# Spreading the extra edges of a graph layer with one product a half instead of two

**Profile.** The page is one execution under the profiler, slowest core; times in us unless marked ns, Lnnn a source line. Parts: engine busy times, 40 slices in busy tenths (PEclk is TensorE's granted clock), DMA queues, the critical chain, the costliest instruction groups (busy, mean ns, idle before and its releaser), DMA issues.

```text
span 2483.8 us, 30307 instructions
## 1 busy us (share of the span) xinstructions
PE 1735.5 (70%) x9426; PEld 1414.2 (57%) x9426; DVE 1831.9 (74%) x3472; ACT 1497.2 (60%) x3164; POOL 1381.7 (56%) x688
## 2 busy tenths in 40 slices
PE   7999999999999999999999999998400000000000
PEld 6788888888888888888888888886200000000000
DVE  7846777877787777777777777777587777676666
ACT  4343555555555555555555545554499998888877
POOL 5034556556656555555555555556496565665654
PEclk9999999999999999999999999999655555555555
DMA  5467888888988898888898888888999999999998
GB/s 192 146 229 213 257 271 268 270 248 273 275 275 252 269 280 252 273 266 264 259 272 266 273 270 256 260 267 246 373 425 426 426 426 426 426 420 411 418 414 351
DMA packets 125251, 750.32 MB, mean 302 GB/s; under 512 B 20777, under 2 KB 20777, under 8 KB 65694
## 3 DMA queue, kind: packets, MB, share of 16 engines
q1 hardware_dynamic: 71422, 615.82, 66.2%
q0 software_dynamic: 53664, 132.51, 20.9%
HBM read 512.70 MB, written 246.22 MB: 306 GB/s over the span
## 4 chain that ended last, share of the span: by engine, by line
PE 62%; DMA 15%; ACT 12%; DVE 6%; POOL 3%; issue 2%; SPq 0%; DVEq 0%; ACTq 0%; POOLq 0%
PE pd L609 13%; PE pd L607 13%; PE pd L608 13%; DMA out<-hx 5%; ACT hx L992 4%; ACT hx L982 4%; DMA hx<-h_scratch 3%; PE px L712 3%; PE pz L712 3%; PE pz L713 3%; PE pz L714 3%; PE px L713 3%; PE px L714 3%; DMA out<-h_out 2%; DMA h_out<-h_scratch 2%
## 5 line engine op out<-in xcount | busy, mean ns | idle before, releaser
L607 PE MATMUL pd<-wc_hi,x_hi 128*128 128x512 f32 x1564 | 626.4, 400 | 17.8 <-DVE wc_lo L1032 15.2
L843 ACT ACTIVATE h_out<-pd 128x512 f32<-128x512 f32 x391 | 233.7, 598 | 636.7 <-PE pd L609 636.3
L609 PE MATMUL pd<-wc_hi,x_lo 128*128 128x512 f32 x1564 | 613.4, 392 | 0.0
L608 PE MATMUL pd<-wc_lo,x_hi 128*128 128x512 f32 x1564 | 611.5, 391 | 0.0
L1513 POOL DMA_INDIRECT h_scratch<-zz,si x156 | 299.5, 1920 | 451.5 <-ACT zz L890 234.0
L1538 POOL TENSOR_TENSOR hx<-hx,scale_b 128x2560 f32<-128x2560 f32 (+1 forms) x72 | 338.1, 4708 | 192.5 <-DMA hx<-h_scratch 192.5
L607 PEld LDWEIGHTS pd<-wc_hi,x_hi 128*128 128x128 f32 x1564 | 294.6, 188 | 76.3 <-issue 16.2
L609 PEld LDWEIGHTS pd<-wc_hi,x_lo 128*128 128x128 f32 x1564 | 294.4, 188 | 64.0
L608 PEld LDWEIGHTS pd<-wc_lo,x_hi 128*128 128x128 f32 x1564 | 295.3, 189 | 58.0
L1462 POOL DMA_INDIRECT xn<-x,gi x156 | 279.3, 1790 | 47.7 <-issue 43.1
L835 ACT ACTIVATE x_hi<-raw 128x640 fp32r<-128x640 f32 (+1 forms) x316 | 227.4, 724 | 52.2 <-DMA raw<-xT_whole 52.1
(11 more groups left out here) (267 smaller groups left out, 3519.6 us busy)
## 6 DMA issues: line engine op xcount, KB each, us to landing
raw<-xT_whole SPq DMA_DIRECT2D x78, 1280.0 KB, 7.8
h_scratch<-h_out SPq DMA_DIRECT2D x78, 1280.0 KB, 11.3
hx<-x SPq DMA_DIRECT2D x78, 1280.0 KB, 20.7
hs<-h_scratch SPq DMA_DIRECT2D x76, 1280.0 KB, 7.3
hx<-h_scratch SPq DMA_DIRECT2D x59, 1280.0 KB, 15.4
out<-hx SPq DMA_DIRECT2D x59, 1280.0 KB, 18.1
h_out<-h_scratch SPq DMA_DIRECT2D x18, 1280.0 KB, 15.4
out<-h_out SPq DMA_DIRECT2D x18, 1280.0 KB, 18.6
```

Source lines behind the costliest of these rows:

```text
L607: pe.matmul(pd[i][0:n, :], hi, wc["hi"][:, kc, :], start=kc == 0, stop=False)
L608: pe.matmul(pd[i][0:n, :], hi, wc["lo"][:, kc, :], start=False, stop=False)
L609: last = pe.matmul(pd[i][0:n, :], lo, wc["hi"][:, kc, :], start=False, stop=kc == KC - 1)
L843: act.activation(h_out[0:n, b, t, :], pd[(b + t) % 2][0:n, :], ACT.Copy).then_inc(s_ev, 1)
```

**Starting point.**

| what | before |
|---|---|
| median time | 2482.3 us |
| profiled execution, its own time | 2485.49 us |
| its span in the trace | 2483.8 us |
| TensorE (PE) busy | 1735.5 us, 70% |
| VectorE (DVE) busy | 1831.9 us, 74% |
| ScalarE (ACT) busy | 1497.2 us, 60% |
| GpSimd (POOL) busy | 1381.7 us, 56% |
| chain that ended last, by engine | PE 62%, DMA 15%, ACT 12%, DVE 6% |

**Task.**

```python
summed = segment_sum(x[src], dst, num_segments=n)
cnt = segment_sum(ones(E), dst, num_segments=n)
aggr = summed / maximum(cnt, 1.0)[:, None]
h = aggr @ W_l.T + b_l + x @ W_r.T
h_norm = (h - mean(h, 0)) * rsqrt(var(h, 0) + 1e-5) * gamma + beta
x = layernorm(x + relu(h_norm))
```

**Change tried.** The list of at most 128 extras of a pair becomes two lists of at most 64, one for each half, in partitions 0 to 63 and 64 to 127 of `xe`. For each half the high parts of its 64 rows stand in its own partitions of `xs[:, h]` and the low parts in the other 64, and `spread` is built so that both stacks go to the same rows. So one product of 512 columns per half adds both. The copy to the high part, the subtraction to the low part and the comparison that builds `spread` are issued in pieces of 64 partitions. The ranking of extras in the setup is done for each half by itself. An input with over 64 extras in a half takes the general branch.

```diff
+XL = P // 2
...
-        xe_hi = sr("xe_hi", [P, D], F32R)
-        xe_lo = sr("xe_lo", [P, D], F32R)
+        xs = sr("xs", [P, 2, D], F32R)
...
+        def list_of(h):
+            return slice(h * XL, (h + 1) * XL)
...
             def rank_extras():
                 pe.wait_ge(s_member, 1)
-                for j in range(2):
-                    pe.matmul(banks[1][j][0:EB, 0:HALF], tri[0:EB, 0:EB], half(b2["member"], j), start=True, stop=False)
-                    last = pe.matmul(banks[1][j][0:EB, 0:HALF], ones_b[0:EB, 0:EB], half(b2["sofar"], j),
-                                     start=False, stop=True)
+                for h in range(2):
+                    for j in range(2):
+                        pe.matmul(banks[1 + h][j][0:EB, 0:HALF], tri[0:EB, 0:EB], half(b2[f"member{h}"], j),
+                                  start=True, stop=False)
+                        last = pe.matmul(banks[1 + h][j][0:EB, 0:HALF], ones_b[0:EB, 0:EB], half(b2[f"sofar{h}"], j),
+                                         start=False, stop=True)
...
             def spread_extras(u, h):
+                pe.wait_ge(s_xel, 2 * u + h + 1)
                 if h == 0:
-                    pe.wait_ge(s_xel, u + 1)
                     pe.wait_ge(s_spread, u + 1)
                 if u > 0:
                     pe.wait_ge(s_d, 2 * u + h - 1)
-                to = spread[:, h * P:(h + 1) * P]
-                pe.matmul(spread_to[h][:], to, xe_hi[:], start=True, stop=False)
-                pe.matmul(spread_to[h][:], to, xe_lo[:], start=False, stop=True).then_inc(s_e, 1)
+                pe.matmul(spread_to[h][:], spread[:, h * P:(h + 1) * P], xs[:, h, :], start=True, stop=True).then_inc(s_e, 1)
...
-                act.activation(xe_hi[:], xe[:], ACT.Copy).then_inc(s_xeh, 1)
+                for h in range(2):
+                    act.activation(xs[list_of(h), h, :], xe[list_of(h), :], ACT.Copy).then_inc(s_xeh, 1)
...
-            link(dve.tensor_tensor(va, va, vb, ALU.add))
-            link(dve.scalar_tensor_tensor(b2["member"][a], code, 1.0, va, ALU.is_equal, ALU.mult))
+            dve.memset(b2["sofar1"][a, 0:1, :], 0.0)
+            dve.scalar_tensor_tensor(b2["member0"][a], code, 1.0, va, ALU.is_equal, ALU.mult)
+            link(dve.scalar_tensor_tensor(b2["member1"][a], code, 1.0, vb, ALU.is_equal, ALU.mult))
             for w in range(1, WIN):
-                link(dve.tensor_tensor(b2["sofar"][a, w], b2["sofar"][a, w - 1], b2["member"][a, w - 1], ALU.add))
+                dve.tensor_tensor(b2["sofar0"][a, w], b2["sofar0"][a, w - 1], b2["member0"][a, w - 1], ALU.add)
+                link(dve.tensor_tensor(b2["sofar1"][a, w], b2["sofar1"][a, w - 1], b2["member1"][a, w - 1], ALU.add))
...
             def extras_low(u):
-                dve.wait_ge(s_xeh, u + 1)
-                dve.tensor_tensor(xe_lo[:], xe[:], xe_hi[:].bitcast(F32), ALU.subtract).then_inc(s_xel, 1)
                 if u > 0:
                     dve.wait_ge(s_e, 2 * u)
-                dve.tensor_scalar(spread[:], iota1_f[:], ct[:, u % 4, 17:18], None, ALU.is_equal).then_inc(s_spread, 1)
+                for h in range(2):
+                    dve.wait_ge(s_xeh, 2 * u + h + 1)
+                    dve.tensor_tensor(xs[list_of(1 - h), h, :], xe[list_of(h), :], xs[list_of(h), h, :].bitcast(F32),
+                                      ALU.subtract).then_inc(s_xel, 1)
+                for h in range(2):
+                    cols = slice(h * P, (h + 1) * P)
+                    for to in range(2):
+                        last = dve.tensor_scalar(spread[list_of(to), cols], iota1_f[list_of(h), cols],
+                                                 ct[list_of(h), u % 4, 17:18], None, ALU.is_equal)
+                last.then_inc(s_spread, 1)
...
                         if u >= 1:
-                            pool.wait_ge(s_xel, u)
+                            pool.wait_ge(s_xel, 2 * u)
```

More of the change, by code:

```diff
@@ L174, in bass_sage_batchnorm_residual_layernorm_kernel @@
         e2 = {n: s0(f"e2_{n}", [P, WIN, U], F32) for n in ("a", "b", "c", "d", "srel", "act", "loop")}
-        b2 = {n: s0(f"b2_{n}", [P, WIN, U], BF16) for n in ("slot", "member", "sofar")}
+        b2 = {n: s0(f"b2_{n}", [P, WIN, U], BF16) for n in ("slot", "member0", "member1", "sofar0")}
+        b2["sofar1"] = got[:, 6].rearrange("p w u -> p (w u)").bitcast(BF16)[:, 0:WIN * U].rearrange("p (w u) -> p w u", w=WIN)
         seen = got[:, 1:3].rearrange("p a w u -> p (a w) u")[:, 0:HOTS]
@@ L1025, in _ @@
             dve.memset(valsx[:, :, :, 3:4], 0.0)
-            dve.memset(b2["sofar"][:, 0:1, :], 0.0)
+            dve.memset(b2["sofar0"][:, 0:1, :], 0.0)
             dve.wait_ge(s_wl_in, 16)
@@ L1142, in _ @@
                 lot = slice(j * WIN // 2, (j + 1) * WIN // 2)
-                last = dve.scalar_tensor_tensor(vb[:, lot].rearrange("p w u -> p (w u)"), banks[1][j][a, 0:HALF], 1.0,
-                                                b2["member"][a, lot].rearrange("p w u -> p (w u)"), ALU.add, ALU.mult)
+                for h, v in enumerate((vb, vc)):
+                    last = dve.scalar_tensor_tensor(v[:, lot].rearrange("p w u -> p (w u)"), banks[1 + h][j][a, 0:HALF],
+                                                    1.0 + h * XL, b2[f"member{h}"][a, lot].rearrange("p w u -> p (w u)"),
+                                                    ALU.add, ALU.mult)
             link(last)
-            dve.tensor_copy(xr[a].rearrange("p u w -> p w u"), vb)
-            link(dve.tensor_reduce(cov[a, 1:2], vb, AX.XY, ALU.max))
+            dve.tensor_tensor(xr[a].rearrange("p u w -> p w u"), vb, vc, ALU.add)
+            link(dve.scalar_tensor_tensor(va, vb, float(XL), vc, ALU.add, ALU.max))
+            link(dve.tensor_reduce(cov[a, 1:2], va, AX.XY, ALU.max))
             link(dve.tensor_scalar(cov[a, 1:2], cov[a, 1:2], float(P), None, ALU.is_gt))
```

**Effect.** The kernel needs nearly the same time, 0.4% more.

The kernel after takes 2495.19 us (median of 19 runs, 2487.95 to 2502.13) beside 2485.56 us before on the same chips: ratio 1.004, 95% interval 1.0032 to 1.0048. It is slower, by about 10 us. The profiled execution has a span of 2493.5 us.

A forecast was written before the change was run, and what follows sets the result against it. The prediction took TensorE to bound the kernel between 300 and 1700 us. From 2482 us it took off 35 us and added back 8 us, giving 2455 us; it predicted 2454 us, range 2443 to 2474 us.

The forecast's parts named there:

- TensorE sets the pace, and a product costs 0.22 to 0.23 us of it: Between 300 and 1700 us TensorE bounds the kernel; a 512-column float32 product takes 0.22 to 0.23 us of its stream.
- The saving is about 35 us: One spreading product fewer in each half, two for each of 78 pairs, 156 in all: about 35 us less.
- VectorE gets some 1.2 us more work a turn: Two subtractions of 0.69 us and four comparisons of 0.2 to 0.25 us add some 1.2 us per turn.
- Most of it goes into idle time, and 6 us are lost to tighter turns: Added VectorE work falls mostly into idle time, 4.48 us in one turn; longer TensorE waits for dT_lo take back 6 us.
- 2 us for the longer ranking in the setup: In the setup, the longer ranking of extras adds 2 us.
- The other side: a chain on VectorE in every turn, 2490 us: Rival: VectorE's chain sets all 78 turns, TensorE waits about 0.5 us more per turn than saved; about 2490 us, slower 0.06.

**Why the prediction was wrong.**

The main cause of the outcome: the change saves TensorE one 512-column product a half, 0.45 us a turn (one turn of the loop handles one pair), but makes the chain that feeds the first spreading product of a turn 1.77 us longer (from the start of ScalarE's copies to the end of VectorE's comparisons 3.37 us instead of 1.60). In eight turns, one in ten, that chain starts only when a load of `raw`, the features of the next dense group, has landed, since ScalarE does the copies of the extras behind its split of `raw`. There the chain had 0.3 us of slack on average. TensorE now waits 26.6 us for its first spreading products, 17.4 us of them in these eight turns, where it waited 2.6 us in all. With the copies moved ahead of the fourth dense tile's copy and of the split behind it, all else as in the change, the kernel took 2460.4 us, 0.9912 of the kernel before (0.9894 to 0.993), where the change takes 1.004 of it; the wait fell to 7.4 us.

**TensorE sets the pace, and a product costs 0.22 to 0.23 us of it.** Right where TensorE has no new wait: most of those turns are 0.45 us shorter, and the second phase kept its length.

**The saving is about 35 us.** Right as a price, too large as a gain in this schedule. With the product of the low parts simply left out and nothing added, the kernel before became only 25 to 27 us faster; with ScalarE's copy also moved ahead of the split, 35 to 36 us, of which the move alone gave 5 in the kernel before. In the turns just after a late load the order of work on ScalarE and VectorE, not TensorE, already set the time.

**VectorE gets some 1.2 us more work a turn.** Somewhat small: subtraction and comparison went from 1.04 to 2.50 us of busy time a turn (two subtractions of 0.686 and four comparisons of 0.283 us, beside one of 0.691 and one of 0.348; the comparisons had been put at 0.2 to 0.25 us each), and ScalarE got a second copy of 0.63 us. The Trainium skill says on its page "VectorE: DVE Perf Modes", in the section "Why `tensor_reduce` can't reduce along partition axis", that VectorE streams along the free dimension and each partition lane is a pipeline of its own. This trace agrees: a subtraction over 64 partitions took 686 ns and one over 128 took 691 ns.

**Most of it goes into idle time, and 6 us are lost to tighter turns.** This is the step that failed. It set the added work against the 4.48 us for which VectorE stood idle in one turn, and did not ask when the chain ends there. In that turn the comparison ended 2.2 us before the first spreading product, more than the 1.77 us that were added. The pattern of the turns repeats every ten. Two turns later, in the turn of pair 43, the split that waits for a load stands directly ahead of the copy, and TensorE already waited 0.4 us for the chain's end; that kind of turn was not looked at. Nor is VectorE's idle time slack: in one of the turns with a long wait of TensorE it now stands idle for 5.83 us because the chain's own start is late, and all that was added to VectorE comes after that. Between the first and the last pair 7.5 us were lost instead of 35 gained, a difference of 42 us, not 6. That the place in the chain counts, and not the sum of VectorE's work, is shown by moving the four comparisons ahead of the subtractions: with the same work on every engine the kernel took 2474.0 us, 0.9964 of the kernel before. And with the spreading product issued twice, so that TensorE had no saving, the added work alone cost 34 us (2516.2 us).

The Trainium skill states on the page "PSUM — Partial Sum Buffer", section "Engine vs sequencer instructions", that the queues of ScalarE and VectorE are strictly first in, first out. The trace agrees: the copies of the extras, whose data had landed, started only behind the split that waited 3.48 us for its load, and with the two exchanged they started 5.9 us ahead of it.

**2 us for the longer ranking in the setup.** Too small: the first spreading product came 4.7 us later than before (179.7 beside 175.0 us). The four kernels measured with the longer setup had it between 176.0 and 184.0 us, and the four with the old one between 173.2 and 175.0 us; the mean is 5.2 us later. Each of the four with the longer setup has a stop of TensorE of 0.7 to 5.6 us in the midst of a dense tile, between 148 and 156 us, which none of the others has; its cause stays open. The terms of the forecast add up to 2455 us, and it gives none for the 1 us between that and its 2454 us.

**The other side: a chain on VectorE in every turn, 2490 us.** The time was near that, but by chance. Not every turn is affected: 36 of 77 turns kept the full 0.45 us. And 2490 us does not follow from the 0.5 us a turn, beyond the saving, that was named for it: in 78 turns that makes 39 us, or about 2521 us.

What stays open: why the loads that the tight turns wait for took longer (split 9.8 us after the issue on average, beside 9.0 before). That is 0.8 of the 2.2 us by which the chain ended after TensorE came in these turns. With the copies moved ahead the split starts at 9.7 us as well, and there the first spreading products lose nothing by it. The waits in the turns of pairs 9, 19, ..., 69 (5.4 us) have another start: there VectorE itself is late after four splits of x, and they stay when the copies move.

**What to carry to other kernels.**

Where one engine paces a loop, price each addition to another engine by the chain that it joins, in the turn where that chain ends closest to its use, and not by the idle share of the engine or by one turn of the timeline; when the schedule repeats over several turns, look at each kind of turn once. Before the added work of a change is put down as the price of its saving, see what the start of the chain waits for: a step whose data are there, standing in an engine's order behind a wait for a load, turned a gain of 22 us into a loss of 10 us. Splitting an operation by partitions did not make the pieces cheaper here: two 64-partition passes cost 1.37 us where one of 128 cost 0.69 us.

**What the runs showed of the hardware.**

The same 1280 KB load of `raw`, issued at the same place of the turn, let the split start 7.9 to 10.6 us after its issue in the kernel before, and 8.5 to 10.9 us in the kernel after, over the eight turns of pairs 3, 13, ..., 73: a spread of 2.4 to 2.7 us at a DMA share of 0.86. A comparison of half the columns over half the partitions (64x128) took 283 ns where 128x256 took 348 ns, so four pieces cost 1.13 us instead of 0.35.
